# Gelu written back into its PSUM bank, and the last small expert tiles taken one by one

### Which function is being tuned?

```python
def _L0_ffn_ref(inputs, Wr, br, W1, b1, W2, b2):
    B, T, C = (2, 256, 128)
    E = 8
    K = 2
    DFF = 4 * C
    scores = jax.nn.softmax(inputs @ Wr + br, axis=-1)
    _, top_idx = jax.lax.top_k(scores, K)
    mask = jax.nn.one_hot(top_idx, E, dtype=scores.dtype).sum(-2)
    masked = jnp.where(mask > 0, scores, -jnp.inf)
    weights = jax.nn.softmax(masked, axis=-1)
    hid = jax.nn.gelu(jnp.einsum('btc,ecd->bted', inputs, W1) + b1, approximate=False)
    expert_out = jnp.einsum('bted,edc->btec', hid, W2) + b2
    return jnp.einsum('bte,btec->btc', weights, expert_out)
x = L0_attn_x                                   # (32, 256, 128) f32
...
h = _layernorm(x, axis=-1) * (1 + ca) + sa
x = x + ga * _L0_attn_ref(h, wq, wk, wv, wo)    # 8 heads of 128, rmsnorm and rope on q and k, causal softmax
h = _layernorm(x, axis=-1) * (1 + cb) + sb
x = x + gb * _L0_ffn_ref(h, Wr, br, W1, b1, W2, b2)
return x
```

### What does the change do?

1. Gelu writes its f32 result over its own input in the PSUM bank of the up product instead of into an SBUF buffer `hidden`. ScalarE's f16 cast and VectorE's subtraction read it from PSUM. The next up product into a bank now waits for the subtraction of that chunk (`hid_split`), where it waited for its Gelu (`gelu_done`). The buffer `hidden` is gone, with ScalarE's wait for its reuse; the final sums, which used it later, have a buffer `totals` of their own.
2. The last five small tiles are bodies of their own. There are eight pairs and five singles (38 bodies) in place of ten pairs and one single (36).

```diff
--- before.py
+++ after.py
@@ -39,10 +39,11 @@
     BIG = 2 * TILE
     NBIG = -(-(K * NTOK - E * (BIG - 1)) // BIG)
     NSMALL = (K * NTOK + E * (TILE - 1)) // TILE - 2 * NBIG
-    NPAIR = -(-NSMALL // 2)
+    NSINGLE = 5
+    NPAIR = (NSMALL - NSINGLE) // 2
     SPARE = 2 * NBIG + NSMALL - K * NTOK // TILE
     NENT = NBIG + NSMALL
-    NT = NBIG + NPAIR
+    NT = NBIG + NPAIR + NSMALL - 2 * NPAIR
     LATE = 4
     LAST = NB - LATE
     LT = LATE * TT
@@ -326,8 +327,11 @@
 
         def parts(i):
 
-            return [(i, 0, BIG)] if i < NBIG else [(NBIG + HALVES * (i - NBIG) + k, k * TILE, TILE)
-                                                   for k in range(HALVES) if NBIG + HALVES * (i - NBIG) + k < NENT]
+            if i < NBIG:
+                return [(i, 0, BIG)]
+            if i < NBIG + NPAIR:
+                return [(NBIG + HALVES * (i - NBIG) + k, k * TILE, TILE) for k in range(HALVES)]
+            return [(i + NPAIR, 0, TILE)]
 
         def width(i):
 
@@ -1382,7 +1386,7 @@
         place_y = [sb(f"place_y{k}", [P, BIG // P], I32) for k in range(2 * SLOTS)]
         x_hi = [sb(f"x_hi{k}", [P, BIG], F16) for k in range(AHEAD + 1)]
         x_lo = [sb(f"x_lo{k}", [P, BIG], F16) for k in range(AHEAD + 1)]
-        hidden = [sb(f"hidden{k}", [P, FC, BIG]) for k in range(2)]
+        totals = sb("totals", [P, 4, BIG])
         RING = 3
         hid_hi = [sb(f"hid_hi{k}", [P, FC, BIG], F16) for k in range(RING)]
         hid_lo = [sb(f"hid_lo{k}", [P, FC, BIG], F16) for k in range(RING)]
@@ -1421,7 +1425,7 @@
                 for k in range(CB)]
         rows_l = shared[:, 0:LATE * K * TT * RW].rearrange("p (b j t c) -> p b j t c", b=LATE, j=K, t=TT)
         gated = [sb("gated0", [P, GT, M]), y_pos]
-        sums = [hidden[0][:, k, :].rearrange("p (g m) -> p g m", m=M) for k in range(CS)]
+        sums = [totals[:, k, :].rearrange("p (g m) -> p g m", m=M) for k in range(CS)]
         XT = [ps(f"xt{k}", [P, 512]) for k in range(1)]
         UP = [ps(f"up{k}", [P, 1024]) for k in range(2)]
         DN = ps("down", [P, 512])
@@ -1646,12 +1650,9 @@
 
                     def gelu(k):
                         wait(act, "up_done", FC * n + k + 1)
-                        if k == 0:
-                            wait(act, "hid_split", FC * (n - 1))
                         for one, cols in mine:
-                            nc.scalar.activation(hidden[parity][:, k, cols],
-                                                 UP[k // 2][:, (k % 2) * 512 + cols.start:(k % 2) * 512 + cols.stop],
-                                                 ACT.Gelu, bias=b_t[:, bass.ds(one * FC + k, 1)], scale=1.0 / WS)\
+                            of = UP[k // 2][:, (k % 2) * 512 + cols.start:(k % 2) * 512 + cols.stop]
+                            nc.scalar.activation(of, of, ACT.Gelu, bias=b_t[:, bass.ds(one * FC + k, 1)], scale=1.0 / WS)\
                                 .then_inc(S["gelu_done"], 1)
 
                     def high(k):
@@ -1659,7 +1660,8 @@
                         wait(act, "gelu_done", FC * parts_to(n) + len(mine) * (k + 1) * FC // 2)
                         if k == 0:
                             wait(act, "down_done", n - RING + 1)
-                        nc.scalar.activation(hid_hi[n % RING][:, pair, 0:width(n)], hidden[parity][:, pair, 0:width(n)],
+                        nc.scalar.activation(hid_hi[n % RING][:, pair, 0:width(n)],
+                                             UP[k][:, :].rearrange("p (m t) -> p m t", t=512)[:, :, 0:width(n)],
                                              ACT.Copy).then_inc(S["hid_hi_done"], 1)
                     for k in range(FC):
                         gelu(k)
@@ -1972,7 +1974,8 @@
                         pair = slice(k * FC // 2, (k + 1) * FC // 2)
                         wait(dve, "hid_hi_done", 2 * n + k + 1)
                         for m in range(pair.start, pair.stop):
-                            nc.vector.tensor_tensor(out=hid_lo[n % RING][:, m, 0:width(n)], in0=hidden[parity][:, m, 0:width(n)],
+                            of = UP[k][:, (m % 2) * 512:(m % 2) * 512 + width(n)]
+                            nc.vector.tensor_tensor(out=hid_lo[n % RING][:, m, 0:width(n)], in0=of,
                                                     in1=hid_hi[n % RING][:, m, 0:width(n)], op=ALU.subtract)\
                                 .then_inc(S["hid_split"], 1)
                         if k == 0 and T1:
@@ -2089,7 +2092,7 @@
                     wait(pe, "x_split", n + 1)
                     for k in range(FC):
 
-                        wait(pe, "gelu_done", FC * parts_to(n - 1) + len(parts(n - 1)) * (k + 1) if n else 0)
+                        wait(pe, "hid_split", FC * (n - 1) + k + 1 if n else 0)
                         for one, at in mine:
                             dst = UP[k // 2][:, (k % 2) * 512 + at.start:(k % 2) * 512 + at.stop]
                             cols = bass.ds(one + k * P, P)
```

### What does the profiler show before the change?

How to read it: one execution, slowest core, us unless ns; L and a number is a source line. 1 busy time by engine, 2 the same in 40 slices (tenths; PEclk the granted TensorE clock), 3 DMA queues, 4 the chain that set the end, 5 groups by cost and what they waited for, 6 DMA issues and landing times. The chain is left out here.

```text
span 1089.1 us, 27393 instructions
## 1 busy us (share of the span) xinstructions
PE 1006.7 (92%) x7294; PEld 782.4 (72%) x7294; DVE 897.0 (82%) x2759; ACT 962.8 (88%) x3515; POOL 786.0 (72%) x1197
## 2 busy tenths in 40 slices
PE   5899999999999999999999999999999999999800
PEld 3478888888888888888888888888865555579700
DVE  5778889988888999888888888888767987778837
ACT  6899999999999999999999999999769999999534
POOL 6665567777877777877777777777745777777754
PEclk9999999999999999999999999999999999999955
DMA  5320000001100000000000000000032344331158
GB/s 152 104 73 14 14 18 24 23 26 28 33 23 27 26 24 14 17 17 16 16 14 16 14 15 16 18 14 16 17 103 70 106 127 136 117 92 30 44 196 278
DMA packets 53849, 57.91 MB, mean 53 GB/s; under 512 B 8108, under 2 KB 42783, under 8 KB 53700
## 3 DMA queue, kind: packets, MB, share of 16 engines
q1 hardware_dynamic: 36612, 35.11, 10.9%
q0 software_dynamic: 8640, 16.87, 4.7%
q10 hardware_dynamic: 8448, 4.20, 1.3%
HBM read 33.08 MB, written 23.97 MB: 52 GB/s over the span
## 5 line engine op out<-in xcount | busy, mean ns | idle before, releaser
L753 ACT ACTIVATE squares<-unit 128x128 f32<-128x128 f32 x1024 | 273.3, 303 | 3.6 <-PE unit L1225 3.4
L565 POOL TENSOR_TENSOR roped<-roped,rope_b 128x512 f32<-128x512 f32 x132 | 175.0, 1327 | 92.0 <-DVE rope_b L1085 89.7
L753 ACT ACTIVATION_READ_ACCUMULATOR squares<-unit 128x1 f32 x1024 | 235.4, 236 | 0.0
L1563 POOL DMA_INDIRECT y_rows<-y_out,place_y x142 | 152.2, 1072 | 52.5 <-issue 43.6
L1085 DVE TENSOR_TENSOR rope_b<-unit,sin_sb 128x512 f32<-128x512 f32 x256 | 174.3, 681 | 14.6 <-ACT squares L753 12.3
L731 ACT ACTIVATE probs<-scores,rr 128x256 f32<-128x256 f32 x256 | 124.3, 486 | 43.2 <-issue 29.5
L1046 DVE SCALAR_TENSOR_TENSOR acc<-pv,den,acc 128x128 f32<-128x128 f32 x448 | 145.9, 340 | 0.3
L1312 PEld LDWEIGHTS unit<-ident_wr,roped 128*128 128x128 f32 x1024 | 117.8, 141 | 32.1 <-ACT k_t L770 13.4
L1312 PE MATMUL unit<-ident_wr,roped 128*128 128x128 f32 x1024 | 135.0, 275 | 2.0 <-POOL roped L565 1.9
L574 POOL TENSOR_TENSOR roped<-roped,rr 128x1024 f32<-128x1024 f32 x64 | 121.5, 1900 | 13.1 <-DVE roped L1120 12.2
L594 POOL DMA_INDIRECT x_rows<-rows,place x108 | 109.1, 1010 | 22.6 <-issue 19.9
(11 more groups left out here) (307 smaller groups left out, 3058.6 us busy)
## 6 DMA issues: line engine op xcount, KB each, us to landing
shared<-y_rows SPq DMA_DIRECT2D x16, 512.0 KB, 5.4
x_all<-in_L_attn_x SPq DMA_DIRECT2D x32, 128.0 KB, 2.2
h_late<-in_L_ffn_W SPq DMA_DIRECT2D x16, 256.0 KB, 3.4
out_x<-hidden ACTq DMA_DIRECT2D x16, 256.0 KB, 3.8
rope_b<-x_rows SPq DMA_DIRECT2D x13, 258.0 KB, 2.8
tile_x<-x_rows SPq DMA_DIRECT2D x12, 258.0 KB, 2.7
y_rows<-y_out,place_y POOLq DMA_INDIRECT x142, 2.4
ga_b<-mod_dram SPq DMA_DIRECT2D x32, 64.0 KB, 2.9
```

The lines of the kernel that those rows point to most:

```text
L565: pool.tensor_tensor(out=roped[parity][:, u, heads], in0=roped[parity][:, u, heads], in1=rope_b[:, u % 2, heads], op=ALU.add)\
L753: nc.scalar.activation(squares[:, c * D:(c + 1) * D], UN[0][:, c * D:(c + 1) * D], ACT.Square, accum_out=ssq[parity][:, u * H + c:u * H + ...
L1563: pool.indirect_dma_start(out=y_rows, out_offset=bass.IndirectOffsetOnAxis(ap=place_y[i % (2 * SLOTS)][:, s:s + 1], axis=0), in_=y_out[at] ...
```

### What were the times without the change?

| | |
|---|---|
| time, median of 3 runs | 1092.4 us (1091.99 to 1093.44) |
| the profiled execution | 1090.92 us, span 1089.1 us |
| TensorE busy | 1006.7 us (92%) |
| ScalarE busy | 962.8 us (88%) |
| VectorE busy | 897.0 us (82%) |
| GpSimd busy | 786.0 us (72%) |
| L1652 Gelu, 128x512 (+1 forms) | x184, 99.2 us, mean 598 ns |
| L1975 `hid_lo` (+1 forms) | x144, 92.2 us, mean 682 ns |
| L1563 scatter of result rows | x142, 152.2 us, mean 1072 ns |

### What happened to the run time?

Slower: a run takes 0.63% more time than it did.

The kernel went from 1092.27 us (1091.47 to 1093.44) to 1098.85 us (1096.39 to 1102.42), medians with lowest and highest. The ratio (of the times after to those before) is 1.0063, 95% interval [1.0047, 1.0078]: 6.6 us slower. The profiled execution after took 1101.26 us with a span of 1099.5 us, so it is one of the slower ones.

A forecast was written before the change was run, and what follows sets the result against it. The prediction took TensorE to pace the expert phase, a big body in 6.05 us, GpSimd's scatters almost as slow. Delays of 7.6 us less 0.7 us at the end gave net +6.9 us: 1099.0 us, range 1094.3 to 1103.0.

The forecast's parts named there:

- TensorE's lost lead: Expert phase: TensorE's lead of about a body over VectorE and ScalarE is gone; slower, chance 0.82.
- The first bodies: Body 2's first up product waits for a subtraction that began at 817.70; TensorE comes out about 1.9 us later.
- The table loads: Bodies 4 and 7: ScalarE loads another function's table and Gelu's again, put at 1.5 and 2.0 us.
- VectorE's counts: Body 7: VectorE work counted with the table loads of that body, together 2.0 us.
- VectorE's table work of body 10: Table work ahead of the subtraction at 876.60 costs some 1.5 us.
- bodies 5, 8 and 9 together: Delays in bodies 5, 8 and 9, 0.7 us together.
- the strongest way to a faster kernel: Delays overlap; shorter PSUM accesses and finer tail win 2.5 us more than is lost: 1089.9 us; faster, chance 0.07.
- The ordinary big bodies: Up product of chunk 2 starts after the subtraction it needs, some 0.4 us left: costs nothing.
- The end of the phase: GpSimd's scatters set the end, their number stays; two waits of 0.25 us and a little stretching go: 0.7 us won.
- the terms ahead of the end: Delays of the first bodies, table loads, table work and bodies 5, 8 and 9, summed to 7.6 us later.

### Why the sum was right and its terms were not

**The cause.** (A body is one turn of the software pipeline over the expert tiles; a body's up product is the first thing TensorE does in it.) Before, TensorE could make the next up product as soon as Gelu had read a chunk; now only when ScalarE has also cast it and VectorE has subtracted it. In the first twelve bodies, where routing work and function tables hold VectorE and ScalarE up, TensorE runs into that wait, most of all in bodies 0 and 1. There it has no down product to make meanwhile, and its next up product came 4.55 and 3.81 us after the last before the change, against 6.05 in a steady body; how much of the loss goes with that and how much with the routing work, no run separates. With the first twelve bodies kept in the SBUF buffer the kernel took 1091.66 us, as the kernel before (ratio 0.9998 [0.9989, 1.0008]); with the full change it took 1098.85 us (ratio 1.0063 [1.0047, 1.0078]). The single bodies without the bank change took 1091.81 us.

**That the loss comes from TensorE's lost lead** was forecast, and these runs bear it out. The time, 1099.0 us predicted and 1098.85 us measured, was right partly by luck, as its terms show. (The terms came to +6.9 us, which with 1092.4 us makes 1099.3 and not 1099.0.)

**The first bodies were forecast at 1.9 us and cost 5.7 us in the trace**, 4.75 us by keeping bodies 0 to 2 alone in the buffer (1094.10 us). This is the step that failed most. The forecast put body 2's old start beside the old time of body 1's subtraction, 2.9 us later, and followed that difference on. But the subtraction's time did not stand still:
- body 1's up product is itself stopped, 2.98 us, by body 0's subtraction, which the forecast did not look at (ScalarE has routing work and Gelu's table to load ahead of body 0's Gelu);
- a small routing product stands behind it in TensorE's order, VectorE's work behind that product, and the next subtraction behind that work, so the first delay comes back as a second of 2.92 us. With that work of VectorE moved behind body 1's subtraction, body 2's up product started 5.5 us after body 1's instead of 8.2 (2.7 us less, of which some 1.2 us are the clock's by an estimate from three traces), and still waited 1.46 us;
- after these idles TensorE ran at the lower clock (granted 0.77 from 811 to 826 us, 1.00 before). With extra matmuls in the gaps the clock stayed at 1.00 and bodies 0 to 2 took 2.3 us less (21.47 against 23.78); with the idles at 1.94 and 1.46 us, as in the kernel with that work moved, it also stayed at 1.00. The Trainium skill, TensorE: Matmul & The Clock Gate, section "What's actually happening", says that the clock has two levels and is set by how busy the array has been; this trace agrees, with 0.43 us between matmuls at the lower and 0.22 at the higher.

**The table loads were forecast at 1.5 us in body 4 and, with VectorE's counts, 2.0 us in body 7.** From body 4's up product to body 5's it takes 7.70 us instead of 6.06: 1.6 us, so the first was sized well. Body 7 cost 0.4 us (6.43 instead of 6.06 us between the up products of bodies 8 and 9, as body 8's later chunks wait for body 7's subtractions). It has no table load at all. It runs a Tanh, and the forecast took for granted that this needs another table; it follows a Gelu without a load, in both kernels. ScalarE's timeline around it, after, and then the table loads of body 4:

```profile
856.57 1.02 ACT L1663 ACTIVATE hid_hi<-up 128x1024 f16<-128x1024 f32 x1
857.49 0.20 ACT L1616 ACTIVATE tanh_l<-gap_l 128x8 f32<-128x8 f32 x1
857.78 0.69 ACT L1632 ACTIVATE y_cols<-down,b_t 128x512 f32<-128x512 f32 x1
```

```profile
837.74 1.28 ACT L1603 ACT_TABLE_LOAD   x1
839.03 0.23 ACT L1603 ACTIVATE exp_l<-less_l 128x32 f32<-128x32 f32 x1
839.17 0.67 ACT L1632 ACTIVATE y_cols<-down,b_t 128x512 f32<-128x512 f32 x1
839.86 1.28 ACT L1655 ACT_TABLE_LOAD   x1
...
844.87 0.39 PE L2099 MATMUL up<-x_hi,w_hi 128*128 128x512 f16 x1 [1.36 <-DVE hid_lo L1978]
```

**VectorE's table work of body 10 was forecast at 1.5 us and cost 0.2, bodies 5, 8 and 9 together at 0.7 and cost nothing.** Before, VectorE worked without a pause from 843.9 to 883.6 us and fell behind: body 10's subtractions began 6.8 us after its up product, against 3.9 us in a steady body. After, TensorE was already 8 us late there, VectorE had caught up (it waited 0.81 us for ScalarE ahead of the subtraction at 855.53), and body 10's subtractions began 5.1 us after its up product; between the up products of bodies 11 and 12 it takes 6.51 us instead of 6.29. Delays of this kind overlap. The forecast added them, though it named just this as the strongest way to a faster kernel.

**The ordinary big bodies were forecast to cost nothing**, with 0.4 us left between a subtraction and the up product that needs it. Right: ten of them take 60.53 us before and after. The pairs of small tiles had no term in the forecast. There the margin is gone: before, up products of pairs start 6.11 us apart, after, 6.56 and 6.11 us in turn.

**The end of the phase was forecast to win 0.7 us, and it won 0.7 us in the trace (91.74 against 92.41 us), by other amounts.** With the bank change alone 1.4 us were lost there, with the single bodies alone 1.1 us won, and on top of the bank change they are worth 2.1 us in the trace (93.82 to 91.74 us) and 1.0 us by the medians (1099.86 to 1098.85 us), with intervals that overlap.

So the terms ahead of the end came to 7.6 us where the trace has 7.9 before the end of the phase, since 3.9 us too little (3.8 in the first bodies, 0.1 in body 4) met 3.6 us too much (1.6 in body 7, 1.3 in body 10, 0.7 in bodies 5, 8 and 9).

Left open: the times of the full change spread over 6 us (1096.39 to 1102.42), those of the kernel before over 2. A clock that falls at one moment or another in the first bodies would do that. The mean granted clock of the whole run points that way: it was 0.974 in the two fastest (1096.39 and 1096.74 us) and 0.969 to 0.970 in the three slowest (1100.67, 1100.95 and 1102.42 us), and with the clock kept up by extra matmuls five times lay within 1.5 us. But one run of 1100.08 us had 0.974 as well, and no run shows where the clock was low.

### What carries over to other kernels?

Before a buffer is given up and a PSUM bank held until the last reader is done, follow the new wait in the bodies with the most side work and in the first ones, where the pipeline is not yet full, not in the steady ones: 0.4 us of margin was enough for ten big bodies, and the first three lost 5.7 us. Where a delayed product stands ahead of a small one that feeds the side work, the delay goes round the loop; follow the loop with the new times instead of comparing old ones. A delay of several places in a row is not the sum of what each would cost alone, and an idle TensorE can cost again through its clock.

### What did the runs show of the hardware?

GpSimd's scatter instructions got shorter without being touched. From 890 to 960 us, the groups by line of GpSimd, before, after, with the single bodies alone (subtraction from SBUF, as before), and with bodies 0 to 11 buffered (this stretch from PSUM):

```profile
L1563 POOL DMA_INDIRECT y_rows<-y_out,place_y x53 | 55.8, 1053 | 16.2 <-issue 16.2
```

```profile
L1567 POOL DMA_INDIRECT y_rows<-y_out,place_y x49 | 48.2, 983 | 20.2 <-issue 12.5 <-DVE y_out L1994 7.7
```

```profile
L1567 POOL DMA_INDIRECT y_rows<-y_out,place_y x52 | 54.6, 1051 | 15.9 <-issue 15.9
```

```profile
L1571 POOL DMA_INDIRECT y_rows<-y_out,place_y x54 | 53.1, 983 | 17.7 <-issue 15.5 <-DVE y_out L2004 2.1
```

Where the subtraction reads both of its inputs from SBUF a scatter takes 1051 to 1053 ns on average, where one of them comes from PSUM 983 ns. It is the overlap that counts: in the kernel before, between 880 and 1046 us, scatters that ran beside such a subtraction took 1.11 us on average and the others 0.98, in the kernel after both 0.98. The Trainium skill, SBUF — State Buffer, section "Who interferes with whom", states that a VectorE instruction with two SBUF inputs contends with a GpSimd instruction that reads SBUF, and one with at most one SBUF input, outside VectorE's two-port modes, does not; these four kernels agree. No time was seen to come of it: the end of the phase was 1.4 us longer with the bank change alone than before, and with both changes (91.74 us) no shorter than with the single bodies alone (91.28). Behind 1026 us in the kernel before, scatters took 0.98 us already, one each 1.29 us.

The other things not expected are the Tanh that needed no table after Gelu, while the Exp of body 4 took a load of 1.28 us and Gelu another, and the lower clock after idles of 3 us. The clock was not the same in all kernels even where their code is: in body 0, from 806 to 810 us, it was 0.53 and 0.61 in the two halves before, and 1.00 after. ScalarE's accesses got a little shorter: from 890 to 960 us a Gelu of 128x512 took 687 ns on average with its result in SBUF and 665 ns with it in PSUM, and the cast of 128x1024 took 1052 ns from SBUF and 1019 ns from PSUM. TensorE sets the pace there, so this won nothing.
